# Another division and order of the last layer's end in a four-layer graph kernel

**Trace summary.** How to read it: one execution, slowest core, us unless ns; L and a number is a source line. 1 busy time by engine, 2 the same in 40 slices (tenths; PEclk the granted TensorE clock), 3 DMA queues, 4 the chain that set the end, 5 groups by cost and what they waited for, 6 DMA issues and landing times.

```text
span 150.5 us, 2704 instructions; the slowest of 8 cores (147.8 to 150.5 us)
## 1 busy us (share of the span) xinstructions
PE 124.6 (83%) x805; PEld 108.4 (72%) x805; DVE 90.8 (60%) x330; ACT 81.4 (54%) x189; POOL 79.2 (53%) x161
## 2 busy tenths in 40 slices
PE   0097949779999999999999999999999999982510
PEld 0064528436998998899997889998889999971400
DVE  0124353898798934578787059737449686597561
ACT  3015661249795498854367980633968075851702
POOL 7005029712899870695067648266082876235422
PEclk9999999999999999999999999999999999999555
DMA  2999993000000000000000000000000100100102
GB/s 55 197 302 307 326 360 131 2 0 0 7 2 0 4 0 0 0 0 7 0 0 0 0 0 4 0 2 0 0 7 8 64 0 4 68 2 0 72 0 70
DMA packets 2466, 7.52 MB, mean 50 GB/s; under 512 B 530, under 2 KB 915, under 8 KB 1939
## 3 DMA queue, kind: packets, MB, share of 16 engines
q1 hardware_dynamic: 2160, 7.28, 15.3%
q10 hardware_dynamic: 292, 0.08, 0.3%
HBM read 6.31 MB, written 1.05 MB: 49 GB/s over the span
## 4 chain that ended last, share of the span: by engine, by line
PE 69%; issue 10%; POOL 7%; DMA 5%; DVE 4%; ACT 2%; DVEq 0%; POOLq 0%; ACTq 0%
PE ps_n L385 6%; PE ps_n L387 6%; PE ps_n L386 6%; DMA w<-in_w 5%; PE ps_r L385 4%; PE ps_r L386 4%; PE ps_r L387 4%; POOL rstd L1171 4%; PE ps L445 3%; PE ps L452 2%; PE ps L513 2%; PE ps L434 2%; PE ps L616 2%; PE ps_h L385 1%; PE ps_z L387 1%
## 5 line engine op out<-in xcount | busy, mean ns | idle before, releaser
L1171 POOL TENSOR_TENSOR rstd<-var,half 128x4 f32<-128x4 f32 (+1 forms) x20 | 17.9, 895 | 23.7 <-DVE var L867 15.7
L792 ACT ACTIVATE x<-res,shift,rstd 128x128 f32<-128x128 f32 x38 | 15.8, 491 | 10.3 <-POOL shift L1177 10.3
L385 PE MATMUL ps_n<-h_hi,w_hi 128*128 128x256 f32 x72 | 21.1, 293 | 0.3 <-issue 0.3
L387 PE MATMUL ps_n<-h_hi,w_lo 128*128 128x256 f32 x72 | 20.5, 285 | 0.0
L386 PE MATMUL ps_n<-h_lo,w_hi 128*128 128x256 f32 x72 | 20.5, 285 | 0.0
L385 PEld LDWEIGHTS ps_n<-h_hi,w_hi 128*128 128x128 f32 x72 | 13.6, 189 | 1.0 <-issue 1.0
L386 PEld LDWEIGHTS ps_n<-h_lo,w_hi 128*128 128x128 f32 x72 | 13.6, 189 | 0.1
L387 PEld LDWEIGHTS ps_n<-h_hi,w_lo 128*128 128x128 f32 x72 | 13.6, 189 | 0.0
L852 DVE BATCH_NORM_STATS2 stats<-res 128x6 f32<-128x128 f32 x48 | 10.7, 281 | 0.4
L1199 POOL TENSOR_TENSOR h_lo<-h,h_hi 128x512 fp32r<-128x512 f32 x3 | 4.2, 1397 | 11.9 <-ACT h_hi L726 11.9
L385 PE MATMUL ps_r<-h_hi,w_hi 128*128 128x264 f32 x32 | 9.7, 302 | 0.0
(11 more groups left out here) (267 smaller groups left out, 400.4 us busy)
## 6 DMA issues: line engine op xcount, KB each, us to landing
inputs<-in_inputs SPq DMA_DIRECT2D x3, 1024.0 KB, 17.4
staging<-in_conv SPq DMA_DIRECT2D x1, 1152.0 KB, 12.5
out<-x SPq DMA_DIRECT2D x3, 256.0 KB, 2.0
staging<-in_gates SPq DMA_DIRECT2D x1, 576.0 KB, 14.9
inputs<-in_inputs SPq DMA_DIRECT2D x1, 512.0 KB, 6.7
inputs<-in_inputs SPq DMA_DIRECT2D x2, 256.0 KB, 8.6
matrices<-in_matrices SPq DMA_DIRECT2D x1, 256.0 KB, 8.9
out<-x SPq DMA_DIRECT2D x2, 128.0 KB, 1.8
```

The source lines that it names most:

```text
L385: pe.matmul(ps, wh, hi, start=start, stop=False)
L387: return pe.matmul(ps, wl, hi, start=False, stop=stop)
L792: act.activation((col2 if i == 0 else col)(out, q), (col2 if i < 2 else col)(src, q), ACT.Identity, bias=shift[i][:, j:j + 1], scale=rstd[ ...
L1171: pool.tensor_tensor(rstd[i][:, c], var[i][:, c], half[:, 0:b - a], ALU.pow).then_inc(s_rstd[i], 1)
```

**Timings so far.**

| what | value |
|---|---|
| device time, median of 3 runs | 152.25 us (152.19 to 152.33) |
| profiled execution: its own time | 152.34 us |
| span of its slowest core | 150.5 us (8 cores: 147.8 to 150.5) |
| busy PE / DVE / ACT / POOL | 124.6 / 90.8 / 81.4 / 79.2 us |
| share of the chain that ended last: PE / issue / POOL / DMA / DVE / ACT | 69 / 10 / 7 / 5 / 4 / 2 % |

**Task.**

```python
x = _layernorm(x + _L0_gnn_ref(x, nodemask, adj, L0_gnn_W))           # masked softmax attention, scores times adj
x = _layernorm(x + _L1_gnn_ref(x, adj, L1_gnn_weight, L1_gnn_bias))   # adj @ (x @ W) + bias
x = _layernorm(x + _L2_gnn_ref(x, adj, ...))                          # 17-tap conv, distance messages, gated unit
x = _layernorm(x + _L3_gnn_ref(x, adj, L3_gnn_W, L3_gnn_b))           # "layer 3", below
return x

def _L3_gnn_ref(node_features, adj_matrix, W, b):
    degree = jnp.sum(adj_matrix, axis=-1)
    d_inv_sqrt = jnp.power(degree, -0.5)
    ...
    norm_adj = adj_matrix * d_inv_sqrt[:, :, None] * d_inv_sqrt[:, None, :]
    transformed = jnp.einsum('bnf,of->bno', node_features, W) + b
    output = jnp.einsum('bnm,bmo->bno', norm_adj, transformed)
    return jax.nn.relu(output)
```

**Change tried.** The last piece (14,16) is divided into graphs 14 and 15 behind the scaling. For both, TensorE adds the bias by a product of the adjacency and `bias3_d` into the output bank, ahead of the main product; VectorE scales graph 14 and ScalarE graph 15. ScalarE does the relu of the last four graphs, VectorE the degree factor together with the residual, and VectorE both last norms. GpSimd's `root_norm` is split in two functions, and no shift is computed where VectorE applies the norm. The layer-0 weights lead SyncE's queue, the mask row ScalarE's. Every engine's list has a new order.

```diff
+ENDS = [*BACK[:-1], (LAST[0], LAST[0] + 1), (LAST[0] + 1, LAST[1])]
+RELU_ON_ACT = [12, 14, 15]
...
 # SyncE
+            sp.dma_start(w0[:, :], w0_d).then_inc(s_w0, 16)
             load_part(0, XT, ADJ)
             load_part(0, X, X)
+            sp.dma_start(matrices[:, 0:4 * P], matrices_d[:, 0:4 * P]).then_inc(s_matrices, 16)
             load_part(0, ADJT, ADJT)
-            sp.dma_start(matrices[:, 0:4 * P], matrices_d[:, 0:4 * P]).then_inc(s_matrices, 16)
...
 # TensorE
             def aggregate3(a, b):
-                pe.wait_ge(s_lin3d, back(b))
-                for q in range(a, b):
-                    mm = pe.matmul(col(bank3(a), q), part(ADJT, q, q + 1), col(lin3_d, q), start=True, stop=True)
+                pe.wait_ge(*((s_scaled, 1) if a == GRAPHS - 1 else (s_lin3d, back(b))))
+                for q in range(a, b):
+                    mm = pe.matmul(col(out_bank(a), q), part(ADJT, q, q + 1), col(lin3_d, q), start=a < LAST[0], stop=True)
...
+            def aggregate_bias(a, b):
+                pe.wait_ge(s_bias3d, back(b))
+                pe.wait_ge(s_gw2, back(b) if a == LAST[0] else back(LAST[0]))
+                pe.matmul(col(out_bank(a), a), part(ADJT, a, b), col(bias3_d, a), start=True, stop=False)
...
-            interp(0, 2); interp(2, 4); scores(0, 2); spread_mask(0); scores(2, 4); spread_mask(1); turn_prob(0, 2)
-            spread_mask(2); attend(0, 2); turn_prob(2, 4); spread_rows(); attend(2, 4); spread_mask(3); aggregate(0, 2)
+            spread_mask(0); spread_mask(1); spread_mask(2); interp(0, 2); interp(2, 4); scores(0, 2); scores(2, 4)
+            turn_prob(0, 2); spread_mask(3); attend(0, 2); turn_prob(2, 4); attend(2, 4); spread_rows(); aggregate(0, 2)
...
+            weigh3(8, 12); pass_messages(3); gates_x(12, 14); aggregate3(8, 12); gates_nmp(12, 14); gates_x(14, 16)
+            gates_conv(12, 14); gates_nmp(14, 16); gates_conv(14, 16); aggregate_bias(14, 15); weigh3(12, 14)
+            turn_y(12, 14); turn_y(14, 16); weigh3(14, 16); aggregate_bias(15, 16); aggregate3(12, 14)
+            aggregate3(14, 15); aggregate3(15, 16)
...
 # ScalarE
-                act.dma_start(w0[:, :], w0_d).then_inc(s_w0, 16)
                 act.dma_start(mask_row, mask_d).then_inc(s_mask_in, 16)
...
+            def scale_last(q):
+                i = q % Q
+                act.wait_ge(s_lin3ps, back(GRAPHS))
+                act.wait_ge(s_scale3, back(GRAPHS))
+                act.wait_ge(s_out3ps, ends(GRAPHS - Q))
+                act.activation(col(lin3_d, q), col(bank3(q), q), ACT.Identity, scale=scale3[:, i:i + 1]).then_inc(s_scaled, 1)
+
+            def relu_last(a, b):
+                act.wait_ge(s_out3ps, ends(b))
+                free(act, s_x4, b - Q)
+                act.activation(res3[:, cols(a, b)], out_bank(a)[:, cols(a, b)], ACT.Relu).then_inc(s_relu_last, 1)
...
-            gate_n(14, 16); norm3(8, 12); norm2(12, 14); norm2(14, 16); norm3(12, 14)
+            gate_n(14, 16); norm3(8, 12); norm2(12, 14); scale_last(15); relu_last(12, 14); norm2(14, 16)
+            relu_last(14, 15); relu_last(15, 16)
...
 # VectorE
+                if a == LAST[0]:
+                    i = a % Q
+                    dve.tensor_scalar(col(lin3_d, a), col(bank3(a), a), scale3[:, i:i + 1], None, ALU.mult).then_inc(s_lin3d, 1)
+                    return
...
             def residual3(a, b):
-                dve.wait_ge(s_relu3, back(b))
                 dve.wait_ge(s_x3, b)
+                if a in RELU_ON_ACT:
+                    ...
+                    for q in range(a, b):
+                        ins = dve.scalar_tensor_tensor(out=col(res3, q), in0=col(res3, q), scalar=dm[:, q:q + 1], in1=col(x3, q),
+                                                       op0=ALU.mult, op1=ALU.add)
...
-            centre_matrix(); moments(1, 2, 4); norm1(0, 2); norm1(2, 4); low_parts(CONV1); low_parts(EVEN_A)
-            low_parts(EVEN_B); low_x2T(0); logits(4, 8); low_h1(0); take_emb(0); sum_h1(0); bias_msg(0); logits(8, 12)
...
-            reset_gate(14, 16); keep(14, 16); update(14, 16); moments(3, 8, 12); moments2(12, 14); moments2(14, 16)
-            moments(2, 12, 14); moments(2, 14, 16); scale_lin3(12, 14); scale_lin3(14, 16); relu3(12, 14)
-            residual3(12, 14); relu3(14, 16); moments3(12, 14); residual3(14, 16); moments3(14, 16); moments(3, 12, 14)
-            moments(3, 14, 16); norm3(14, 16)
+            low_parts(CONV1); moments(0, 2, 4); centre_matrix(); norm0(0, 2); norm0(2, 4); degrees(1); residual1(0, 2)
+            residual1(2, 4); moments(1, 0, 2); moments(1, 2, 4); take_centred(); norm1(0, 2); norm1(2, 4); logits(4, 8)
+            low_x2T(0); low_parts(EVEN_A); low_parts(EVEN_B); logits(8, 12); take_emb(0); low_h1(0); bias_msg(0)
...
+            conv_low(3); relu3(8, 12); moments3(8, 12); moments(3, 8, 12); keep(12, 14); reset_gate(12, 14)
+            reset_gate(14, 16); update(12, 14); keep(14, 16); update(14, 16); moments2(12, 14); moments2(14, 16)
+            moments(2, 12, 14); moments(2, 14, 16); scale_lin3(12, 14); scale_lin3(14, 16); residual3(12, 14)
+            moments3(12, 14); residual3(14, 15); residual3(15, 16); moments3(14, 16); moments(3, 12, 14)
+            moments(3, 14, 16); norm3(12, 14); norm3(14, 16)
...
 # GpSimd
-            root_norm(3, 4, 8); bias3(12, 14); residual3(8, 12); bias3(14, 16); root_norm(3, 8, 12)
-            root_norm(2, 12, 14); scale_bias3(12, 14); root_norm(2, 14, 16); scale_bias3(14, 16); root_norm(3, 12, 14)
-            root_norm(3, 14, 16)
+            shift_mean(3, 4, 8); scale_bias3(8, 12); conv_cross(3); residual3(8, 12); bias3(12, 14); bias3(14, 16)
+            root(3, 8, 12); shift_mean(3, 8, 12); root(2, 12, 14); scale_bias3(12, 14); shift_mean(2, 12, 14)
+            root(2, 14, 16); scale_bias3(14, 16); shift_mean(2, 14, 16); root(3, 12, 14); root(3, 14, 16)
```

More of the change, by code:

```diff
@@ L68, in mid, with ends @@
     return max(0, -(-q // Q))
+def ends(q):
+    return sum(a < q for a, _ in ENDS)
 def back(q):
@@ L206, in bank3, with out_bank @@
         def bank3(a):
-            return ps_0 if a == LAST[0] else ps_n if a >= GRAPHS - Q else ps_3
+            return {12: ps_n, 13: ps_n, 14: ps_0, 15: ps_z}.get(a, ps_3)
+        def out_bank(a):
+            return {14: ps_2, 15: ps_h}.get(a, bank3(a))
         def mask_bank(g):
@@ L279, in pieces_to, with by_vector, shifts_to @@
             return front(q) if i < 2 else back(q)
+        def by_vector(i, a):
+            return a < Q if i < 2 else i == 3 and a >= GRAPHS - Q
+        def shifts_to(i, q):
+            pieces = FRONT if i < 2 else BACK
+            return sum(a < q and not by_vector(i, a) for a, _ in pieces)
         def slot(i, q):
@@ L615, in weigh3 @@
                 for q in range(a, b):
-                    mm = pe.matmul(col(bank3(a), q), col(y, q), w3c[:, :], start=True, stop=True)
+                    mm = pe.matmul(col(bank3(q), q), col(y, q), w3c[:, :], start=True, stop=True)
                 mm.then_inc(s_lin3ps, 1)
             def aggregate3(a, b):
-                pe.wait_ge(s_lin3d, back(b))
+                pe.wait_ge(*((s_scaled, 1) if a == GRAPHS - 1 else (s_lin3d, back(b))))
                 for q in range(a, b):
-                    mm = pe.matmul(col(bank3(a), q), part(ADJT, q, q + 1), col(lin3_d, q), start=True, stop=True)
+                    mm = pe.matmul(col(out_bank(a), q), part(ADJT, q, q + 1), col(lin3_d, q), start=a < LAST[0], stop=True)
@@ L631, in _ @@
[L631 to L640, removed]
@@ new lines, in _ @@
+            interp(12, 16); aggregate(4, 8); scores(12, 16); weigh1(4, 8); pass_messages(0); taps(0, 16, 26)
+            gates_x(0, 4); turn_x2(1); gates_nmp(0, 4); conv1(1); aggregate(8, 12); gates_conv(0, 4); weigh1(8, 12)
+            taps(1, 0, 2); taps(1, 2, 4); message(1); turn_prob(12, 16); taps(1, 4, 12); taps(1, 12, 18); turn_v(1)
+            turn_y(0, 4); attend(12, 16); distance(1); taps(1, 18, 22); taps(1, 22, 26); pass_messages(1); gates_x(4, 8)
+            turn_x2(2); gates_nmp(4, 8); gates_conv(4, 8); conv1(2); weigh3(0, 4); aggregate(12, 16); message(2)
@@ L802, in norm1 @@
                 apply(1, x2, res1, a, b, s_x2)
+            def scale_last(q):
[8 more added lines that the diff above has]
+                act.activation(res3[:, cols(a, b)], out_bank(a)[:, cols(a, b)], ACT.Relu).then_inc(s_relu_last, 1)
             def norm2(a, b):
-                free(act, s_res3, back(b - Q))
+                free(act, s_res3, ends(b - Q))
                 apply(2, x3, turn_bank(a), a, b, s_x3)
@@ L818, in _ @@
[L818 to L822, removed]
@@ L828, in _ @@
-            gate_n(14, 16); norm3(8, 12); norm2(12, 14); norm2(14, 16); norm3(12, 14)
+            fetch(); take_mask(0); take_mask(1); take_inter(0, 2); take_inter(2, 4); take_mask(2); exps(0, 2)
+            take_probT(0, 2); exps(2, 4); take_probT(2, 4); high_parts(CONV1); high_parts(EVEN_A); high_parts(EVEN_B)
```

(71 more changed lines are left out.)

54 lines of the change are left out of this document (18 added, 36 removed).

**Predicted.** TensorE was taken as the bound between front and end, with gains only at both ends: 1.9 us at the end plus 0.6 in front, less 0.3, gives 2.2 us off 152.25, so 150.05 us, range 149.0 to 151.4.

**Outcome.** The kernel now needs 4.3% less time.

The changed kernel takes **145.59 us** (median of 4 runs, 145.50 to 145.96) against 152.23 us before: a ratio of 0.9568, 95% interval 0.955 to 0.9585. It is 6.6 us faster; 2.2 us were forecast, with a range that ended at 149.0.

What follows compares the result with a forecast made beforehand.

Steps and rivals of the forecast that it cites:

- the sum of the end: At the kernel's end, earlier second scale, divided last scaling with moved relu, and directly following last power: 1.9 us gained together.
- that the mask products ahead of layer 0 delay the first product: In the front, three mask products ahead of everything delay the first product but leave the places between later ones; no separate size.
- that TensorE has nothing to gain between the front and the end: Between front and end TensorE is the bound, so the new order gains almost nothing there and can only add stalls.
- 0.6 us net: In the front, gain from moving the rows product behind the second attention product and the mask products ahead of everything.
- 1.66 us for the rows product off the chain: In the front, `spread_rows` of 1.66 us moves from ahead of the second attention product to behind it.
- 0.3 us given back: Loss of 0.3 us taken for extra handoffs and worse places in the new lists.
- the strongest way to a slower kernel: Layer 0's logits preceding x2T's low part, later gates and similar places open 2.7 us of TensorE waits: 152.75 us; slower: 0.08.
- the full stretch: Middle stretch at full clock with TensorE busy 29.70 of 30 us, taken to show that almost nothing can be gained.
- the second scale was to come 1.0 us earlier: At the end, second `scale3`, at 141.15, comes about 1.0 us earlier as the power and shift of graphs 8 to 12 leave.
- Dividing the last scaling and moving the relu: At the end, two engines for the last scaling and relu on ScalarE bring the last statistics another 0.4 us forward.
- the 0.5 us forecast: At the end, the last power directly follows the one before, without minus-mean and shift: about 0.5 us off its start.

**Why the prediction was wrong.**

The direction was right and the sum of the end nearly so, and the size was wrong by a factor of three, 2.2 us forecast and 6.6 measured, because two of its steps were wrong: that the mask products ahead of layer 0 delay the first product, and that TensorE has nothing to gain between the front and the end.

**Main cause of the measured outcome: an order by which TensorE waits less, in the front, in the middle and at the end.** The mask products run while the inputs are still on their way, and the probabilities of graphs 4 to 8 are there when TensorE turns to them. In the traces of the median core the front (from the first product to layer 1's first aggregation) is 3.1 us shorter, the middle (to the last gate product) 2.1 and the end 1.7. Putting parts back one at a time cost 2.8 us for the front of TensorE's and ScalarE's lists, 2.8 us for the middle lists (with some 0.4 of the end, as the moments of graphs 8 to 12 went back with them) and 1.4 us for the rest of the end, in sum 7.0 where the whole change brought 6.6. Putting the old DMA starts back cost 2.4 us, which is not added to these: the mask row then lands late, and the new front needs it early.

**The front, forecast at 0.6 us net, measured at 2.8 us put back and 2.3 us alone.** The failed step took the three mask products ahead of layer 0 as a delay of the first product, as if the mask row landed about as late as before. Started first on its queue, the row landed at 2.61 us instead of 7.01 us in the slowest cores, so that the products ran from 4.46 to 6.1 us, when the inputs weren't there yet: they cost nothing. With the old DMA starts the row landed at 7.09 and the first product began 1.65 us later in the median core. What the masks leave behind was mis-sized too: with 1.66 us for the rows product off the chain and 0.6 us net, next to nothing was left for them. In the chain of layer 0 a mask product of 0.79 us costs its own length and also a copy of 0.60 us on ScalarE, behind which the next copy waits (0.96 us of idle TensorE with the old lists). With masks and rows product out of the way, the 15.27 us from the first product to layer 1 became 12.5 to 12.8, in cores that run all of it at the lower clock rate.

**The middle, forecast at almost nothing and 0.3 us given back, measured at 2.1 us in the traces and 2.8 us put back.** The failed step was to take one stretch, 60 to 90 us with TensorE busy for 29.70 of 30, for everything between the front and the end. One wait stood at the head of the middle, between 27 and 37 us: four transpositions took 1.50 us because each waited for an exponential, and 0.60 us with the logits of graphs 4 to 8 moved ahead. The attention products of these graphs, 1.1 us, now run ahead of the first tap product with no time added there (14.3 us from layer 1's first aggregation before, 14.2 after). Put back alone in the changed kernel, the old place of these logits and exponentials cost 2.2 us. That is its price in the new TensorE list, where those attention products stand ahead of the taps, and not what the move brought to the old kernel; the new place in the old list was not tried.

This is the very place that the prediction named as the strongest way to a slower kernel. It had seen that the logits delay the low part of x2T on VectorE and had not asked whether VectorE had time there. It had: the logits began at 26.47 us instead of 29.41 with the old middle behind the same front, and the low part even so at 28.19 instead of 28.80, since the low parts of the taps now stand behind it.

The other 1.0 us of the middle is gained behind the first tap product, in the part that the full stretch was to stand for. A busy share of 99% does not rule that out, as two products of the kernel before show:

```profile
129.84 0.28 PE L385 MATMUL ps_h<-conv_hi,w_hi 128*128 128x256 f32 x1
129.96 0.28 PE L386 MATMUL ps_h<-conv_lo,w_hi 128*128 128x256 f32 x1
```

The second starts 0.12 us after the first, and each record lasts 0.28, so the next product can come up to 0.16 us late without any idle time between the records. From the first tap product to the last gates TensorE's records leave 0.5 us idle before and 0.8 us after, and yet the same work takes 1.0 us less. At which places of the lists it was gained, no run shows.

**The end, forecast at 1.9 us, measured at 1.7 in the median core and 1.3 in the slowest.** Its sum held better than its terms, and that is in part luck. In the slowest cores the second scale was to come 1.0 us earlier for want of the power of graphs 8 to 12; counted from the last gate product it came only 0.3 us earlier (6.8 us behind it and 7.1 before). The power did go, from 137.18 to 127.68 us, but layer 2's own variance had come only 0.3 us before its power began (138.39 and 138.68 us), and the second piece's power still waits behind minus-mean and shift. Dividing the last scaling and moving the relu gave 0.6 us, not 0.4: the last statistics end 10.2 us behind the last gate product and not 11.1. The last power starts 0.66 us behind the one before it and not 1.16, the 0.5 us forecast, of which 0.4 reach the end of the last norm. With the code and order of the end put back and the early moments kept, 1.4 us were lost.

**The clock.** The cores differ in when TensorE reaches its high rate. The granted clock of core 1, the fastest of the changed kernel at 141.5 us (after the time: busy us and instructions by engine, clock, DMA share and GB/s):

```profile
10.00:15.00 5.00, 3.65 (x14) 2.58 (x15) 2.60 (x15) 3.41 (x13) 0.00 (x0) 0.78 0.98 319
15.00:20.00 5.00, 3.50 (x11) 2.10 (x11) 4.13 (x17) 2.18 (x5) 3.04 (x5) 0.50 1.00 332
20.00:25.00 5.00, 4.54 (x22) 3.44 (x20) 3.48 (x16) 0.97 (x2) 3.63 (x4) 0.70 0.50 192
25.00:30.00 5.00, 4.45 (x26) 2.84 (x25) 4.52 (x15) 4.14 (x13) 0.00 (x0) 1.00 0.00 0
```

Here the clock is at 0.50 of full speed, 1.2 GHz, from 15 to 20 us and back at 2.4 GHz from 25 us, after a first stretch at the high rate from about 9 us on. In a core without such an early stretch this column shows 1.00 from the start, as no record of the clock comes ahead of the rise; the products tell the rate there. In the slowest core of the changed kernel those of layer 0 last 0.42 us each, as in core 1 at 0.50, and 0.28 us from 26 us on, as in core 1 at 1.00. Before, two of the eight cores had an early stretch, in the changed kernel five. The Trainium skill, page "TensorE: Matmul & The Clock Gate", section "Part 1: The HAM clock gate", says that the gate passes one of two levels, 1.2 or 2.4 GHz, and that the number of products at the lower one differs from run to run; these rows show no third level (a share between 0.50 and 1.00 is the mean of a stretch), and the number differs here between cores of one execution.

The slowest core sets the time, and in both kernels it is one without an early stretch, at the high rate from about 26 us on. Between these two the first aggregation is 3.0 us earlier and the whole span 6.4 us shorter, so an earlier rise of the clock is not what made the kernel faster. The same holds for the run with the front lists put back: in its slowest core layer 0 takes 15.25 us and not 12.77, all of it at the low rate in both, and from there to the last gates 109.1 and 109.2 us. The clock does take part in what the parts cost. The old middle behind the new front took 111.0 to 111.2 us in the cores in which the high rate came at most 3.9 us after layer 1's first aggregation, 111.5 to 112.0 where it came after 4.4 to 5.2 us and 112.2 from 5.9 us on; the new middle took 108.9 to 109.2 in all. So the middle is worth about 2.1 us in the first cores and 3.0 in the last, which fits 2.1 between the two traces (111.1 us in every core before) and 2.8 put back. What the times would be with the clock held fixed was not tried.

**What to carry to other kernels.**

Ask of every piece of fixed preparation (masks, bias rows, low parts of weights) whether it can run before the first large input lands, and start its own small transfer first; a few us of TensorE, and of the engine that copies its results, then leave the chain. Don't read the slack of a long pipelined kernel off one full stretch in its middle, nor off a busy share near 100%, which hides waits shorter than the overlap of two records (0.16 us here): look for short idle times of the bounding engine at the seams between stages, and for groups of products that last longer than the same group does elsewhere (four in 1.50 us against 0.60). When work is moved ahead of a critical step, compare the time at which that step's other operand arrives before calling it a loss.

**What the runs showed of the hardware.**

- A transfer of 8 KB started 0.44 us earlier landed 4.4 us earlier (started at 0.72 and landed by 2.61, against 1.16 and 7.01 in the slowest cores). With it 64 KB of weights stood ahead in the same queue, and the first 512 KB of the inputs were already started on the other; the row was in at 7.01 us, ahead of these weights (7.6). Put back, both effects came back together (7.09 us), so whether the weights ahead of it or the inputs beside it held the row up stays open. The Trainium skill, page "DMA: Bandwidth & Descriptors", section "Queues, rings and completion order", says that each DMA engine takes packets of its queues in turn and the descriptors of one queue in order; which of the two held the row up, no run here separates.
- The weights, first on SyncE's queue at 0.73 us, landed 2.0 us after their start, and first on ScalarE's queue beside the inputs' loads 6.9 us after it, in the slowest cores. Since the inputs' own landing then sets the first product (7.17 us), this brought nothing: the median core begins 0.3 us later than before.
